# Feed-forward attention: parts of the later heads made on GpSimd right behind the norms; more identity products in three other blocks

## The edit

In FFN attention (run twice) GpSimd takes over all of VectorE's five kinds of operation for the split of heads 6 to 15, under new semaphores (`late_...`), and starts as soon as the heads are normed. ScalarE copies the high part of those keys ahead of the turn of pair 1 rather than behind it, and the two middle parts ahead of the turn of pair 2 rather than behind the first exponential. VectorE's split functions lose their second call. In latent preparation 3 more identity products follow the turn of the latents and 6 come ahead of the wait for the ranks; in gated attention 1 comes in each of three steps over the chunks, 2 ahead of the inner product and 4 behind it; capped attention begins with 12 rather than 8.

```diff
@@ -644,6 +645,33 @@
                 pool.wait_ge(s["cleared"], 2)
                 pool.memset(k_parts[:, :, MAX_COL:MAX_COL + 1], 1.0).then_inc(s["cleared"], 1)
 
+                part = sets[1]
+                rows = part.stop - part.start
+                hi_q, _, lo_q = q_slots(q_parts[:, part, :])
+                _, _, lo_k = k_slots(k_parts[:, part, :])
+                q = qk_flat[:, 0, part, :]
+                pool.wait_ge(s["normed_qk"], NT)
+                pool.wait_ge(s["qk_weight"], 1)
+                pool.tensor_tensor(q, q, m.g16[:, 0:8].unsqueeze(1).to_broadcast([P, rows, 8]), ALU.mult
+                                   ).then_inc(s["late_weighted"], 1)
+                pool.wait_ge(s["late_weighted"], 1)
+                pool.tensor_copy(hi_q, q.unsqueeze(2).to_broadcast([P, rows, 3, 8])).then_inc(s["late_hi_q"], 1)
+                pool.wait_ge(s["late_hi_q"], 1)
+                pool.tensor_tensor(rest[:, 0, part, :], q, q_parts[:, part, 8:16], ALU.subtract
+                                   ).then_inc(s["late_rest_q"], 1)
+                pool.wait_ge(s["late_hi_k"], 1)
+                pool.tensor_tensor(rest[:, 1, part, :], qk_flat[:, 1, part, :], k_parts[:, part, 16:24],
+                                   ALU.subtract).then_inc(s["late_rest_k"], 1)
+                pool.wait_ge(s["late_mid_q"], 1)
+                pool.wait_ge(s["late_rest_q"], 1)
+                pool.tensor_tensor(lo_q, rest[:, 0, part, :], q_parts[:, part, 32:40], ALU.subtract
+                                   ).then_inc(s["late_split"], 1)
+                pool.wait_ge(s["late_mid_k"], 1)
+                pool.wait_ge(s["late_rest_k"], 1)
+                pool.tensor_tensor(lo_k, rest[:, 1, part, :], k_parts[:, part, 8:16], ALU.subtract
+                                   ).then_inc(s["late_split"], 1)
+
                 for g in range(NG - 1):
                     widen(pool, m, s, g)
                     scale_nums(pool, m, s, g)
                     else:
-                        pe.wait_ge(s["split"], 2 if 2 * pair < FIRST_HEADS else 4)
+                        pe.wait_ge(s["split"] if 2 * pair < FIRST_HEADS else s["late_split"], 2)
                     if turn_before(i) is not None:
...
 
 
-                def split_keys(part):
+                def split_keys(part, when=""):
                     hi_k, _, _ = k_slots(k_parts[:, part, :])
-                    act.copy(hi_k, three(qk_flat[:, 1, part, :], part, 3)).then_inc(s["hi_k"], 1)
-
-
-                def split_rest(n, part):
+                    act.copy(hi_k, three(qk_flat[:, 1, part, :], part, 3)).then_inc(s[when + "hi_k"], 1)
+
+
+                def split_rest(part, when=""):
                     _, mid_k, _ = k_slots(k_parts[:, part, :])
                     _, mid_q, _ = q_slots(q_parts[:, part, :])
-                    act.wait_ge(s["rest_q"], n + 1)
-                    act.copy(mid_q, three(rest[:, 0, part, :], part, 2)).then_inc(s["mid_q"], 1)
-                    act.wait_ge(s["rest_k"], n + 1)
-                    act.copy(mid_k, three(rest[:, 1, part, :], part, 2)).then_inc(s["mid_k"], 1)
+                    act.wait_ge(s[when + "rest_q"], 1)
+                    act.copy(mid_q, three(rest[:, 0, part, :], part, 2)).then_inc(s[when + "mid_q"], 1)
+                    act.wait_ge(s[when + "rest_k"], 1)
+                    act.copy(mid_k, three(rest[:, 1, part, :], part, 2)).then_inc(s[when + "mid_k"], 1)
 
 
                 act.wait_ge(s["normed_qk"], NT)
                 split_keys(sets[0])
-                split_rest(0, sets[0])
+                split_rest(sets[0])
+                split_keys(sets[1], "late_")
                 lay("kq", 1)
-                split_keys(sets[1])
+                split_rest(sets[1], "late_")
                 lay("kq", 2)
                 lay("max", 0)
...
                                        ).then_inc(s["probs"], 1)
-                        if g == 0 and u == 0:
-                            split_rest(1, sets[1])
                         if u == 0 and g + 1 < HEAD_PAIRS:
                             lay("max", g + 1)
...
@@ -954,20 +981,17 @@
                                               item_banks(item)[:, :, at:at + (i + 1) * P], AX.X, ALU.max,
                                               negate=True).then_inc(s["maxed"], 1)
 
-                split(0, sets[0])
-                split_low(0, sets[0])
+                split(sets[0])
+                split_low(sets[0])
                 lay(0)
                 for part in range(3):
                     largest(0, part)
                 for part in range(3):
                     largest(1, part)
-                split(1, sets[1])
 
                 for g in range(HEAD_PAIRS):
                     if g + 2 < HEAD_PAIRS:
                         largest(g + 2, 0)
-                    if g == 0:
-                        split_low(1, sets[1])
                     for part in (1, 2):
                         if g + 2 < HEAD_PAIRS:
                             largest(g + 2, part)
@@ -1321,7 +1345,7 @@
                     pe.wait_ge(s["normed"], 2 * t + 2)
                     mm = pe.transpose(m.ps[7][:, t * P:(t + 1) * P], m.H[:, t, :], m.ident)
                 mm.then_inc(s["turned"], 1)
-                fill(pe, m, m.ps[4], 3)
+                fill(pe, m, m.ps[4], 6)
 
 
                 pe.wait_ge(s["laid"], 1)
@@ -1331,7 +1355,7 @@
                     pe.matmul(m.ps[3 + t % 2][:], m.NCT[:, t * P:(t + 1) * P], m.w["m_dv"],
                               start=True, stop=True).then_inc(s["v1"], 1)
 
-                keep_warm(pe, m, m.ps[7], 0)
+                fill(pe, m, m.ps[1], 6)
 
                 pe.wait_ge(s["kept"], 1)
                 pe.matmul(m.ps[6][:, 8:12], m.t["before"], m.small[:, 20:24], start=True, stop=False,
@@ -2064,6 +2088,7 @@
                 mm.then_inc(s["delta"], 1)
 
                 for c in range(1, NT):
+                    fill(pe, m, m.ps[6], 1)
                     pe.wait_ge(s["state"], 2 * c)
                     for h in range(2):
                         q = slice(64 * h, 64 * h + 64)
@@ -2072,6 +2097,7 @@
                                        start=True, stop=True)
                 mm.then_inc(s["mem_sum"], 1)
 
+                fill(pe, m, m.ps[6], 2)
                 pe.wait_ge(s["vbeta"], 1)
                 for h in range(2):
                     pe.wait_ge(s["attn"], h + 1)
@@ -2080,6 +2106,7 @@
                                        b.attn[:, h, c * P:(c + 1) * P],
                                        b.vbeta[:, c, 64 * h:64 * h + 64], start=True, stop=True)
                 mm.then_inc(s["intra_sum"], 1)
+                fill(pe, m, m.ps[2], 4)
 
             @block.scalar
             def _(act):
@@ -2370,7 +2397,7 @@
 
             @block.tensor
             def _(pe):
-                keep_warm(pe, m, m.ps[7], 8)
+                keep_warm(pe, m, m.ps[7], 12)
                 ln_tensor(pe, m, s, 2)
```

More of the change, by code:

```diff
@@ L630, in ffn_attention @@
                        "proj squared vcopy head_sum head_mean head_std head_rstd qk_weight normed_qk weighted cleared "
-                       "hi_q hi_k rest_q rest_k mid_q mid_k split turned laid laid_by_vector max_scores maxed "
+                       "hi_q hi_k rest_q rest_k mid_q mid_k split late_weighted late_hi_q late_hi_k late_rest_q "
+                       "late_rest_k late_mid_q late_mid_k late_split turned laid laid_by_vector max_scores maxed "
                        "scores probs numden numden_out den_turned rden rden_wide spread normed out_sum residual")
@@ L909, in _, with split @@
                 dve.wait_ge(s["cleared"], 3)
-                def split(n, part):
+                def split(part):
                     hi_q, _, _ = q_slots(q_parts[:, part, :])
@@ L917, in split, with split_low @@
                                       ).then_inc(s["weighted"], 1)
-                    dve.wait_ge(s["weighted"], n + 1)
+                    dve.wait_ge(s["weighted"], 1)
                     dve.tensor_copy(hi_q, q.unsqueeze(2).to_broadcast([P, rows, 3, 8])).then_inc(s["hi_q"], 1)
-                    dve.wait_ge(s["hi_q"], n + 1)
+                    dve.wait_ge(s["hi_q"], 1)
                     dve.tensor_tensor(rest[:, 0, part, :], q, q_parts[:, part, 8:16], ALU.subtract
                                       ).then_inc(s["rest_q"], 1)
-                    dve.wait_ge(s["hi_k"], n + 1)
+                    dve.wait_ge(s["hi_k"], 1)
                     dve.tensor_tensor(rest[:, 1, part, :], qk_flat[:, 1, part, :], k_parts[:, part, 16:24],
                                       ALU.subtract).then_inc(s["rest_k"], 1)
-                def split_low(n, part):
+                def split_low(part):
                     _, _, lo_q = q_slots(q_parts[:, part, :])
                     _, _, lo_k = k_slots(k_parts[:, part, :])
-                    dve.wait_ge(s["mid_q"], n + 1)
-                    dve.wait_ge(s["rest_q"], n + 1)
+                    dve.wait_ge(s["mid_q"], 1)
```

(5 more changed lines are left out.)

## The computation

```python
h = _rms(x, n1_w)                                  # x: layer-normed (B, T, 128)
q = _rms(heads(h @ wq.T), qn_w)                    # 16 heads of 8
k = _rms(heads(h @ wk.T), kn_w)
v = heads(h @ wv.T)
scores = einsum('bhqd,bhkd->bhqk', q, k) * 8 ** -0.5
scores = where(causal, scores, -inf)
attn = softmax(scores, axis=-1)
ao = einsum('bhqk,bhkd->bhqd', attn, v) @ wo.T     # then experts on x + ao
```

## Baseline

| what | value |
| --- | --- |
| median of 3 runs | 673.46 us (673.18 to 685.98) |
| profiled execution, its own time | 668.18 us |
| its span, slowest core | 666.4 us (cores 663.0 to 666.4) |
| TensorE busy | 612.3 us (92%) |
| VectorE busy | 410.8 us (62%) |
| ScalarE busy | 300.4 us (45%) |
| GpSimd busy | 137.9 us (21%) |

### Its profile

How to read it: one execution, slowest core, us unless ns; L and a number is a source line. 1 busy time by engine, 2 the same in 40 slices (tenths; PEclk the granted TensorE clock), 3 DMA queues, 4 the chain that set the end, 5 groups by cost and what they waited for, 6 DMA issues and landing times. The chain is left out here.

```text
span 666.4 us, 11755 instructions; the slowest of 8 cores (663.0 to 666.4 us)
## 1 busy us (share of the span) xinstructions
PE 612.3 (92%) x4557; PEld 379.6 (57%) x4557; DVE 410.8 (62%) x978; ACT 300.4 (45%) x556; POOL 137.9 (21%) x130
## 2 busy tenths in 40 slices
PE   3899889989989999999999999988998998889997
PEld 1798744365764454445444445574336567857776
DVE  3455774536478767866876775477453347854456
ACT  0631566745274335336334444155674534154521
POOL 3012000110223534563553363200021000000000
PEclk9899967999999999999999999997799999899999
DMA  9400000000200010001000000000000000300000
GB/s 249 158 1 1 1 1 1 2 2 0 80 1 1 1 40 1 1 1 41 0 1 1 1 1 1 1 2 1 1 2 1 0 1 1 116 1 2 1 1 8
DMA packets 1991, 12.16 MB, mean 18 GB/s; under 512 B 144, under 2 KB 912, under 8 KB 1680
## 3 DMA queue, kind: packets, MB, share of 16 engines
q1 hardware_dynamic: 1936, 11.41, 5.4%
HBM read 11.28 MB, written 0.13 MB: 17 GB/s over the span
## 5 line engine op out<-in xcount | busy, mean ns | idle before, releaser
L1866 DVE TENSOR_REDUCE NM<-banks 128x1 bf16<-128x512 f32 (+3 forms) x128 | 59.8, 491 | 46.8 <-PE banks L467 44.4
L1803 ACT ACTIVATE probs<-banks 128x512 f32<-128x512 f32 (+1 forms) x75 | 39.4, 529 | 76.4 <-PE banks L476 68.4
L953 DVE TENSOR_REDUCE Qp<-banks 128x2 bf16<-128x1024 f32 (+1 forms) x64 | 50.4, 826 | 32.4 <-PE banks L709 32.1
L474 PE MATMUL banks<-Q,K 97*128 97x512 f32 (+3 forms) x128 | 46.0, 454 | 0.0
L474 PE MATMUL banks<-Q,Qp 97*128 97x512 f32 (+3 forms) x128 | 46.0, 458 | 0.0
L428 PE MATMUL banks<-tables_sb 128*128 128x128 f32 x350 | 45.0, 285 | 0.6 <-PEq L1028 0.6
L428 PEld LDWEIGHTS banks<-tables_sb 128*128 128x128 f32 x350 | 42.7, 199 | 2.8 <-issue 2.6
L489 PE MATMUL banks<-probs,ones 128*32 128x512 f32 (+3 forms) x192 | 41.9, 440 | 0.0
L843 ACT ACTIVATE big<-banks 128x1024 f32<-128x1024 f32 (+1 forms) x36 | 31.9, 885 | 20.2 <-PE banks L728 20.2
L396 POOL COPY A<-g16b 128x512 f32<-128x512 f32 x9 | 5.5, 609 | 159.0 <-DVE g16b L390 159.0
L422 PE MATMUL banks<-X,tables_sb 128*128 128x128 f32 x236 | 31.7, 296 | 3.6 <-PEq L1527 1.0
(11 more groups left out here) (436 smaller groups left out, 1491.2 us busy)
## 6 DMA issues: line engine op xcount, KB each, us to landing
weights_sb<-weights SPq DMA_DIRECT2D x1, 4526.0 KB, 23.8
big<-s_weights SPq DMA_DIRECT2D x1, 1856.0 KB, 7.5
big<-m_weights SPq DMA_DIRECT2D x1, 1280.0 KB, 6.5
big<-m_weights SPq DMA_DIRECT2D x2, 640.0 KB, 4.1
tables_sb<-tables SPq DMA_DIRECT2D x1, 985.0 KB, 10.6
weights_sb<-weights SPq DMA_DIRECT2D x1, 832.0 KB, 8.2
X<-x SPq DMA_DIRECT2D x1, 256.0 KB, 3.2
out<-big SPq DMA_DIRECT2D x1, 128.0 KB, 1.9
```

The source lines that it names most:

```text
L474: pe.matmul(bank[:, at:at + WIDTH[kt]], k[:, kt * P:(kt + 1) * P], q[:, kt * P:SEQ], start=(n == 0), stop=False, skip_group_check=True)
L953: dve.tensor_reduce(q_parts[:, n:n + 2, MAX_COL:MAX_COL + 1], item_banks(item)[:, :, at:at + (i + 1) * P], AX.X, ALU.max, negate=True).the ...
L1803: act.activation(probs(k)[:, UNIT_AT[u]:UNIT_AT[u] + cols], m.ps[2 + n % 2][:, 0:cols], ACT.Exp, scale=scale).then_inc(s["probs"], 1)
L1866: dve.tensor_reduce(m.NM[:, i, 96:97], m.ps[place % 2][:, 0:(i + 1) * P], AX.X, ALU.max, negate=True).then_inc(s["maxed"], 1)
```

## Expected

TensorE, not VectorE, was taken to bound the first FFN attention's pair loop. FFN attention's 0.8 us and latent preparation's 0.65 us gave 1.5 us, raised to 3 us for an earlier end of TensorE's slow stretch: 670.5 us, range 662 to 675.5.

## On the chip

Run time stayed within half a per cent, up by 0.44%.

The changed kernel took 677.23 us (median of 20 runs) where the kernel before, measured beside it, took 673.44 us (median of 20): a ratio of 1.0044, 95% interval 1.0026 to 1.0062. The medians are of all 20 executions, while the ratio leaves out the slow ones, in which the cores of one die (four cores) ran longer at a lower clock. The ratio means some 3 us slower, where 3 us faster was forecast. The profiled execution took 673.9 us, the shortest of its 20, and its slowest core spans 672.1 us. The profiled execution of the kernel before took 668.18 us, less than any of the 20 beside the changed kernel (671.84 us or more). So the difference between the two profiles is larger than the measured one; durations of single operations can be compared between them, sums of blocks only with care.

The account below looks back on a forecast made before the run.

Parts of the forecast that it names:

- the step that failed: FFN attention: GpSimd can start when the heads are normed, near 78.8 us; no VectorE cost in the sum.
- The clock: FFN attention: the clock's fall precedes what moves and should stay; some chance of an earlier end raises 1.5 to 3 us.
- The gain: FFN attention: pair 3's turn waits 0.32 us for VectorE's late split; 0.4 us saved in each of two layers, 0.8 us.
- GpSimd's own durations: FFN attention, late split: 0.8 us for each of five operations, 1 to 2.5 us for the threefold copy, 5 to 6.5 us.
- the end of its chain: FFN attention: GpSimd's late split done near 85 us, well before the turn of pair 3 at 93.43 us.
- The way to the slower side: FFN attention: GpSimd slow or slowing VectorE, turns of pair 2 and first maximum 2 us later: 677 us; no separate chance.
- The identity products: Latent preparation: 0.65 us saved if they hold the clock up; gated attention: they mostly fit into gaps, nothing either way.

## Review

### Why the prediction was wrong

**The main cause: GpSimd and VectorE held each other up.** This is the step that failed: the prediction costed GpSimd's new operations by themselves, put what they cost VectorE at nothing in its sum, and let them start the moment the heads were normed, at the same time as the early split, VectorE's own work on heads 0 to 5. In all eight cores and both FFN layers three VectorE operations then took 1.01, 1.02 and 0.95 us instead of 0.46, 0.36 and 0.35 us. TensorE's first turn, the transposition that needs their result, came 4.32 us after the early split began instead of 2.65 us: 1.67 us later in each layer, on the path that everything else waits for. With GpSimd made to wait until the early split was done, and nothing else changed, the durations went back, the first turn came after 2.65 us again, and the kernel measured 0.9945 of the kernel before; as changed it measured 1.0044. With the added identity products taken out instead, the loss stayed (1.0059). GpSimd paid too: its first two operations took 1.04 and 1.09 us, and 0.87 and 0.98 us when they came after the early split.

The Trainium skill's page "SBUF — State Buffer", section "Who interferes with whom", says that a VectorE instruction with two inputs in SBUF contends with a GpSimd instruction that reads SBUF, that one in a two-port mode, which a cast can enter, contends with GpSimd too, and that the later one waits for the whole instruction. The trace agrees that they contend: each slowed operation ends 0.2 to 0.3 us after the GpSimd operation beside it. As that is less than the 0.35 to 0.46 us that they take alone, it doesn't show how much of each was done before the wait. The same section says that a reduction on this chip never contends; the trace agrees, with 5.95 us for eight reductions, GpSimd working beside the first half of them, and 5.95 us without it.

**The clock: wrong step.** The prediction said that the fall of TensorE's clock comes ahead of what moves and would stay, and added 1.5 us for the chance that the low stretch ends earlier. It did not stay. On the slowest core TensorE was busy 0.10 of 2.00 us ahead of the first turn, and the clock fell at 84.9 us instead of 88.4 us. Low stretches of 13.7 to 20.5 us in the first FFN attention became 3.4 to 23.9 us, different from core to core, and the time is that of the slowest core. With seven more identity products in that idle time no core's clock fell before 89.4 us in the first FFN attention, and the longest low stretch of either layer was 17.1 us; the kernel measured 1.0028 then.

**The gain: right in mechanism; its size differs between the layers.** 0.4 us was counted for each FFN layer from a VectorE freed of the split of the later heads. Compared at equal low clock (cores with 17.1 us low in the second FFN attention), the block took 76.1 to 76.4 us before, 75.1 to 75.2 us with GpSimd later, and 77.0 to 77.2 us as changed (76.8 us without the added products). So in the second layer the moved work was worth about 1.1 us, and the contention took 1.6 to 1.9 us. In the first layer, at the same 17.1 us low, it was 75.5 to 75.9 us before and 75.0 to 75.3 us with GpSimd later, worth 0.3 to 0.9 us. At equal clock the changed kernel thus loses about 0.8 us in the second layer; the rest of the 1.6 us by which the second FFN attention of its slowest core is longer goes with 20.5 us of low clock instead of 17.1 us.

**GpSimd's own durations: right; the end of its chain: late.** 0.8 us was estimated for each of five operations and 1 to 2.5 us for the threefold copy; they took 0.79 to 0.80 us (1.04 us for the first, beside VectorE) and 1.09 us. The chain was to be done near 85 us and ended at 87.3 us on the slowest core, because it stood 1.73 and 1.51 us waiting for ScalarE's copies. That cost nothing: the first turn that needs its result came at 95.40 us and did not wait for it.

**The way to the slower side.** The prediction named a VectorE slowed by GpSimd and gave 677 us, but as an unlikely case, and placed the delay at the turns of pair 2 and of the first maximum. It struck at the first turn of all, which comes first in the chain. That 677 us lies near the measured 677.23 us is luck: it stands for 2 us of delay at another place.

**The identity products: half right.** Latent preparation did gain 0.7 to 0.8 us on the cores whose clock fell there (0.65 us was forecast). Gated attention was not neutral: the inner product starts 0.42 us later behind its masks, and the clock, which fell in this block on every core before, no longer fell in it. With the products alone the kernel measured 1.0027. On six of eight cores a low stretch of the clock then reached into capped attention, which took 73.8 to 74.5 us there instead of 72.8 us; that this is the whole of that loss isn't shown.

### What to carry to other kernels

Before work goes to GpSimd, look at what VectorE does at that moment: beside elementwise operations and casts on SBUF each held the other up here, beside reductions from PSUM they didn't disturb each other, so the start of the moved work is worth a wait. Look at the first link of a stage, not only at the wait that the change removes: 1.67 us at the head of a block outweighed what a freed engine gave back. Where the metric is the slowest of eight cores, a change that moves clock falls about can leave the average core as fast and still lose. With TensorE's idle time covered, the spans of the eight cores averaged 663.5 us in the profiled execution, against 664.8 us in that of the kernel before, but the longest was 669.5 us against 666.4 us, and the kernel measured 1.0028.

### What the hardware did that was not expected

With the same program, cores part ways on the clock: in one execution of the changed kernel the first FFN attention took 72.4 us on cores 2 and 5 (3.4 us low) and 78.1 us on cores 1 and 6 (23.9 us low).

That execution also had a granted clock of 0.81 in the first experts on all eight cores, for 4.7 to 15.1 us, and in the second experts on six, for 3.9 to 15.1 us. On core 6:

```profile
159.80:164.90 5.10, 5.10 (x17) 2.72 (x16) 3.11 (x12) 0.93 (x2) 0.00 (x0) 0.81 0.00 0
```

The experts took 0.7 to 2.7 us longer on these cores than in the kernel before. The profiles of the four experiments and of the kernel before have none of it, so it isn't counted to the change, and the part of the difference between the two profiles that lies in the experts isn't either. The Trainium skill's page "TensorE: Matmul & The Clock Gate", in its Part 1, tells of a peak-current limiter that takes a whole die to 13/16 of the clock. 13/16 is the 0.81 of this row, but no run here shows what set it off.
